# One token tile of eight looked up by products with the whole table, in turns of four groups

### Which function is being tuned?

```python
def _L0_ffn_ref(queries, Wq, bq, keys, w_down_embed, w_up_embed):
    ...
    s, idx = jax.lax.top_k(sub_scores, K)                # per token, head and half: 8 of 128
    ...
    indices = jnp.take_along_axis(all_idx, best_pos, axis=-1)   # 8 of 64 pairs: row a * 128 + b
    w_down = w_down_embed[indices]
    w_up = w_up_embed[indices]
    x = jnp.einsum('nd,nhkd->nhk', q_tok, w_down)
    x = jax.nn.gelu(x)
    vals = x * jax.nn.softmax(best_s, axis=-1)
    out = jnp.einsum('nhk,nhkd->nd', vals, w_up)
    return out.reshape(N, T, D)
```

### Which lines change?

The 43 token tiles are now taken in another way. After a group of one and its first tiles, 20 groups form five turns of four steps, named D, E, F and G. Of the eight tiles of a turn, seven go through the ring as before; the eighth ("dense") is computed without a gather. Its queries are multiplied with all 16384 rows of the lower table (`d_x`), ACT takes the gelu of every product (`d_gelu`) into `gs`, DVE builds one-hot matrices of the chosen rows and their softmax weights (`d_spots`), PE multiplies these to a weight for every table row and token (`d_w`), DVE multiplies `gs` by it (`d_weigh`), and PE multiplies the result with all rows of the upper table (`d_o`). The 16384 rows are worked off in two halves, one spread over the steps D and E, the other over E, F and G, and are loaded from DRAM in pieces of four times 128 rows. `d_x` reads the lower table transposed; it is transposed once at the start by PE (`table_turns`) and written to a DRAM buffer.

A step of D has one gathered tile (four units), E, F and G have two each (eight units). After the last turn come the steps 1, 2 and 3 without tiles. The code of a step is no longer one list of stages with conditions but one list for each engine and each kind of step, in which the stages are cut into pieces and mixed. The expert weights are no longer kept whole in SBUF: two experts' weights are held, and ACT issues the loads of the next but one, for every group. The experts use one PSUM bank (`X[0]`) in place of two, the dense tile has the other; the outputs have two buffers in place of four, and many other tiles share memory.

The diff, cut to its core:

```diff
+TURNS = GROUPS // 4
+HALF = EXP // 2
+CH = 4
+NCH = HALF // CH
+ROUND = 8
 UNITS = 4
 UR = HEADS * TOPK // UNITS
 QSUM = 384
 MAGIC = 0x5F3759DF
...
-        w1_s = sb("w1_s", [D, E, HID])
-        w2_s = sb("w2_s", [D, E, HB, D])
+        w1_b = sb("w1_b", [D, 2, HID])
+        w2_b = sb("w2_b", [D, 2, HB, D])
...
+        gs = sb("gs", [128, HALF, 128])
+        tb = sb("tb", [128, 4, CH, D])
+        hot1 = sb("hot1", [128, 2, ROUND // 2, EXP])
+        hot2 = sb("hot2", [128, 2, ROUND // 2, 2, HALF])
+        pick = sb("pick", [128, 3, HEADS * TOPK])
+        cols = sb("cols", [128, 2, 64])
+        own = sb("own", [128, 2, 64])
+        qd = sb("qd", [D, 128])
+        turned = nc.dram_tensor("turned", [2 * NCH * D, CH * EXP], F32, kind="Internal").ap()
...
+        def order(R, k):
+            return {"R": 0, "N": 1}[k] if k in "RN" else R * 4 + 2 + "DEFG".index(k) if k in "DEFG" else 4 * TURNS + 1 + int(k)
+        def units(R, k):
+            if k == "R":
+                return {5 + u: (0, u, 1, N) for u in range(UNITS)}
+            if k == "D":
+                return {2 + 2 * u: (R * 7 + 3, u, 2, 128) for u in range(UNITS)}
+            if k in "NEFG":
+                t = 1 if k == "N" else R * 7 + 4 + 2 * "EFG".index(k)
+                here = {1 + u: (t, u, 0, 128) for u in range(UNITS)}
+                here.update({5 + u: (t + 1, u, 1, 128) for u in range(UNITS)})
+                return here
+            return {}
+        def second(R, k):
...
+        def turn_steps(step, R, more):
+            step(R, "D", (R * 4, NB), (R * 4 - 1, R * 4, NB))
+            step(R, "E", (R * 4 + 1, NB), (R * 4, R * 4 - 2, NB))
+            step(R, "F", (R * 4 + 2, NB), (R * 4 + 1, R * 4 + 1, NB))
+            step(R, "G", (R * 4 + 3, NB), (R * 4 + 2, R * 4 + 3, NB), more)
+        def all_steps(eng, step):
+            step(0, "R", None, None)
+            step(0, "N", (0, REST), None)
+            step(0, "D", (1, NB), (0, 0, REST))
+            step(0, "E", None, (1, 1, NB))
+            step(0, "F", (2, NB), None)
+            step(0, "G", (3, NB), (2, 3, NB))
+            with eng.Fori(1, TURNS - 1) as R:
+                turn_steps(step, R, True)
+            turn_steps(step, TURNS - 1, False)
+            n = 4 * TURNS
+            step(TURNS, "1", (n, NB), (n - 1, n, NB))
+            step(TURNS, "2", (n + 1, NB), (n, n - 2, NB))
+            step(TURNS, "3", None, (n + 1, n + 1, NB))
         block = ctx.enter_context(nc.Block())
@@ -335,7 +417,7 @@
             def load_x(g, nb):
...
-            gather(0, 1, N, True)
-            with pool.Fori(1, GROUPS + 1) as g:
-                gather(g * 2 - 1, 0, 128, False)
-                gather(g * 2, 1, 128, False)
+            gather(0, 0, 1, N, True)
+            gather(1, 1, 0, 128, False)
+            gather(2, 2, 1, 128, False)
+            with pool.Fori(0, TURNS) as R:
+                gather(R * 7 + 3, R * 8 + 3, 2, 128, False)
+                gather(R * 7 + 4, R * 8 + 5, 0, 128, False)
+                gather(R * 7 + 5, R * 8 + 6, 1, 128, False)
+                gather(R * 7 + 6, R * 8 + 7, 0, 128, False)
+                gather(R * 7 + 7, R * 8 + 8, 1, 128, False)
+                gather(R * 7 + 8, R * 8 + 9, 0, 128, False)
+                gather(R * 7 + 9, R * 8 + 10, 1, 128, False)
...
-            def experts(g, nb, lo, hi):
+            def expert_pe(g, nb, i):
                 n = nb * N
...
+                if not (first(g) and i < 1):
+                    pe.wait_ge(x_out, g * USES + i)
...
+                        pe.wait_ge(w_in[e % 2], (g * (E // 2) + (e // 2 + 1)) * 32)
+                    for m in range(2):
+                        k = 2 * half + m
+                        ins = mm(X[0][:, m * n:m * n + n], w1_b[:, e % 2, k * D:(k + 1) * D], x, start=True, stop=True)
...
+            def table_turns():
+                for c in range(2 * NCH):
+                    pe.wait_ge(rows_in[c % 8], c // 8 * 16 + 16)
+                    if c >= 2:
+                        pe.wait_ge(rows_out, c - 1)
+                    for q in range(CH):
+                        ins = pe.transpose(X[c % 2][:, q * EXP:q * EXP + EXP], gs[:, 4 * (c % 8) + q, :], ident[:])
+                    ins.then_inc(rows_ps, 1)
+                pe.wait_ge(rows_out, 2 * NCH)
...
+            def d_x(R, half, lo, hi):
+                for c in range(lo, hi):
+                    if c == 0 and half == 0:
+                        pe.wait_ge(t_qrep, R * 8 + 5)
+                        if not first(R):
+                            pe.wait_ge(d_dve, R * 34)
+                    elif c == 0:
+                        pe.wait_ge(d_dve, R * 34 + 17)
                     else:
-                        pe.wait_ge(x_out, g * USES + (place["hidden", e, 1] + 1))
-                        for m in range(HB):
-                            ins = mm(X[i % 2][:, 0:n], w2_s[:, e, m, :], ht[:, e % 2, m, 0:n], start=(m == 0), stop=(m == HB - 1))
-                    ins.then_inc(x_ps, 1)
+                        pe.wait_ge(d_act, R * 33 + half * 17 + c)
+                    pe.wait_ge(d_tab[c % 4], loads(R, half, c))
+                    for q in range(CH):
+                        ins = mm(X[1][:, q * 128:q * 128 + 128], tb[:, c % 4, q, :], qd[:], start=True, stop=True)
+                    ins.then_inc(d_used, 1)
+            def d_w(R, half, lo, hi):
+                for r in range(lo, hi):
+                    pe.wait_ge(d_hot, R * 32 + half * 16 + r + 1)
+                    if r == 0:
+                        pe.wait_ge(d_act, R * 33 + 17 + half * 16)
+                    else:
+                        pe.wait_ge(d_dve, R * 34 + half * 17 + r)
+                    o = X[1][:, :].rearrange("p (i n) -> p n i", n=ROUND)
+                    for p in range(ROUND // 2):
+                        ins = mm(o[:, 2 * p:2 * p + 2, :], hot1[:, r % 2, p, :], hot2[:, r % 2, p, :, :], start=True, stop=True)
+                    ins.then_inc(d_ps, 1)
+            def d_o(R, half, lo, hi):
+                for c in range(lo, hi):
+                    if c == 0:
+                        pe.wait_ge(d_dve, R * 34 + half * 17 + 16)
+                    pe.wait_ge(d_tab[c % 4], loads(R, half, NCH + c))
+                    for q in range(CH):
+                        i = c * CH + q
+                        ins = mm(X[1][:, 0:D], gs[:, i, :], tb[:, c % 4, q, :], start=(i == 0), stop=(i == HALF - 1))
+                    ins.then_inc(d_used, 1)
             pe.wait_ge(consts, NCONST)
@@ -706,101 +1004,654 @@
             a_kv_of(0, REST)
             a_out(0, REST)
             t_turn(0, N)
...
+                elif k == "D":
+                    expert(2)
+                    expert(3)
+                    gates_out()
+                    t_turn(early[0], 128)
+                    expert(4)
+                    d_x(R, 0, 0, 1)
+                    early_scores(0, 1)
+                    early_scores(1, 2)
+                    expert(5)
+                    early_scores(2, 3)
+                    early_scores(3, 4)
+                    d_x(R, 0, 1, 2)
+                    expert(6)
+                    rows_of(a_tokens)
+                    d_x(R, 0, 2, 3)
+                    expert(7)
+                    expert(8)
...
+                    d_x(R, 0, 13, 14)
+                    per_batch(l_out, 2)
+                    routed(l_out2)
+                    expert(20)
+                    d_x(R, 0, 14, 15)
+                    sums(8)
+                    expert(21)
+                    d_x(R, 0, 15, 16)
+                    expert(22)
+                    turn_out()
+                    d_turn(R)
+                    expert(23)
+                    routed(route0)
+                    next_expert(0)
+                    d_w(R, 0, 0, 1)
+                    routed(route1)
+                    next_expert(1)
+                    d_w(R, 0, 1, 2)
+                    routed(route2)
+                elif k == "E":
...
+            def d_gelu(R, half, lo, hi):
+                for c in range(lo, hi):
+                    act.wait_ge(d_used, chunk(R, half, c) + 1)
+                    act.activation(gs[:, c * CH:c * CH + CH, :].rearrange("p a n -> p (a n)"), X[1][:, :], ACT.Gelu_apprx_tanh)\
+                        .then_inc(d_act, 1)
+                    i = half * NCH + c + 4
+                    if c + 4 < NCH:
+                        act.dma_start(tb[:, c % 4, :, :].rearrange("p a d -> p (a d)"), turned[i * D:i * D + D, :]).then_inc(d_tab[c % 4], 16)
+                    else:
+                        i = half * HALF + (c + 4 - NCH) * CH
+                        act.dma_start(tb[:, c % 4, :, :], table.rearrange("(a b) w -> a b w", b=EXP)[:, i:i + CH, D:ROW])\
+                            .then_inc(d_tab[c % 4], 16)
...
+                    f = (e + 2) % E
+                    act.dma_start(w1_b[:, e % 2, :], w1[:, f * HID:f * HID + HID]).then_inc(w_in[e % 2], 16)
```

(150 more changed lines are left out.)

2598 lines of the change are left out of this document (2140 added, 458 removed).

### What did one profiled run look like?

How to read it: one execution, slowest core, us unless ns; L and a number is a source line. 1 busy time by engine, 2 the same in 40 slices (tenths; PEclk the granted TensorE clock), 3 DMA queues, 4 the chain that set the end, 5 groups by cost and what they waited for, 6 DMA issues and landing times.

```text
span 3655.4 us, 49810 instructions
## 1 busy us (share of the span) xinstructions
PE 2671.7 (73%) x10589; PEld 1681.6 (46%) x10631; DVE 2141.2 (59%) x13273; ACT 1983.8 (54%) x5053; POOL 2627.3 (72%) x2772
## 2 busy tenths in 40 slices
PE   4455767777776877778787777778777777877588
PEld 2132545454454544445454444545454454545356
DVE  4355565565666556566656556665655666565542
ACT  1334465555556555555656555565655556565554
POOL 3777777777777777777777777777777777777730
PEclk7567778877888878788788788888877888887788
DMA  3233333333334333333333334333343333333320
GB/s 101 79 107 109 107 109 107 110 111 107 111 106 111 105 111 111 107 109 106 111 107 110 111 108 110 106 111 105 111 110 108 111 107 111 106 111 108 106 60 3
DMA packets 155456, 379.63 MB, mean 104 GB/s; under 512 B 50602, under 2 KB 66860, under 8 KB 154924
## 3 DMA queue, kind: packets, MB, share of 16 engines
q0 software_dynamic: 135168, 358.12, 34.5%
q1 hardware_dynamic: 20012, 19.10, 1.7%
HBM read 368.62 MB, written 2.79 MB: 102 GB/s over the span
## 4 chain that ended last, share of the span: by engine, by line
POOL 59%; issue 21%; PE 13%; DVE 4%; ACT 2%; DMA 1%; POOLq 0%; SPq 0%; DVEq 0%; ACTq 0%
POOL ring L456 59%; PE bank_u L533 2%; PE bank_x L679 2%; PE bank_s L524 2%; PE bank_l L609 1%; PE bank_l L617 1%; PE bank_l L605 1%; PE bank_x L675 1%; DVE ring L1214 1%; DMA ring<-in_table_dram,idx 1%; PE bank_l L571 1%; ACT ring L860 1%; ACT ht L921 1%; PE bank_l L584 0%; ACT vx L809 0%
## 5 line engine op out<-in xcount | busy, mean ns | idle before, releaser
L456 POOL DMA_INDIRECT ring<-in_table_dram,idx x2752 | 2624.8, 954 | 891.6 <-issue 888.9
L1214 DVE CUSTOM_DVE_ANT_0 ring<-ring,bank_q 128x128 f32<-128x128 f32 (+1 forms) x2752 | 587.1, 283 | 704.2 <-DMA ring<-in_table_dram,idx 634.5
L860 ACT ACTIVATE ring<-ring,vu 128x128 f32<-128x128 f32 (+1 forms) x2752 | 820.8, 388 | 84.8 <-DVE vu L1220 84.8
L533 PE MATMUL bank_u<-ring,ident 128*128 128x512 f32 (+1 forms) x1376 | 747.9, 694 | 106.5 <-ACT ring L860 106.5
L675 PE MATMUL bank_x<-z3t,w_s 128*128 128x255 f32 (+1 forms) x1408 | 436.9, 445 | 194.5 <-ACT ht L921 194.5
L921 ACT ACTIVATE ht<-bank_x,b_s 128x255 f32<-128x255 f32 (+1 forms) x704 | 289.8, 464 | 422.4 <-PE bank_x L675 420.7
L533 PEld LDWEIGHTS bank_u<-ring,ident 128*128 128x128 f32 (+1 forms) x1376 | 306.6, 229 | 451.6 <-issue 323.3
L675 PEld LDWEIGHTS bank_x<-z3t,w_s 128*128 128x128 f32 x1408 | 293.4, 221 | 300.2 <-ACT ht L921 217.9
L679 PE MATMUL bank_x<-ht,w_s 128*128 128x255 f32 (+1 forms) x1408 | 360.6, 402 | 21.9 <-ACT ht L921 21.9
L679 PEld LDWEIGHTS bank_x<-ht,w_s 128*128 128x128 f32 x1408 | 282.0, 206 | 78.5 <-ACT ht L921 37.7
L524 PE MATMUL bank_s<-ck,qt_s 128*128 128x512 f32 (+1 forms) x344 | 261.5, 853 | 22.1 <-ACT qt_s L809 13.3
(11 more groups left out here) (197 smaller groups left out, 3584.6 us busy)
## 6 DMA issues: line engine op xcount, KB each, us to landing
ring<-in_table_dram,idx POOLq DMA_INDIRECT x2752
w_s<-in_w_dram SPq DMA_DIRECT2D x2, 2048.0 KB
x_s<-in_xg_dram SPq DMA_DIRECT2D x21, 191.2 KB, 4.1
out_dram<-acc SPq DMA_DIRECT2D x21, 127.5 KB, 3.3
h1p<-h SPq DMA_DIRECT2D x43, 42.5 KB
h<-h2p SPq DMA_DIRECT2D x43, 42.5 KB
ring<-in_pq_w_dram SPq DMA_DIRECT2D x1, 512.0 KB, 3.6
ring<-in_pkeys_dram SPq DMA_DIRECT2D x1, 512.0 KB, 4.3
```

Of the source, the lines that this page charges most:

```text
L456: pool.indirect_dma_start(ring[0:rows, u, k, :], None, table, bass.IndirectOffsetOnAxis(ap=idx[0:rows, j, c:c + 1], axis=0)).then_inc(gath ...
L533: ins = mm(U[0:rows, :], ident[0:rows, 0:rows], ring[0:rows, u, 4 * c:4 * c + 4, D:ROW], start=(u == 0 and c == 0), stop=(u == UNITS - 1 a ...
L860: ins = act.activation(up, up, ACT.Copy, scale=vu[0:rows, u, k:k + 1])
L1214: ins = dve.tensor_tensor_reduce(w, w, qrep[r, j, :], 1.0, 0.0, ALU.mult, ALU.add, xu[r, k:k + 1])
```

### What were the times without the change?

| what | value |
|---|---|
| time, median of 3 | 3655.65 us (3655.44 to 3655.87) |
| the profiled execution | 3657.16 us |
| its span in the profile | 3655.4 us |
| busy: PE, PEld | 2671.7 us (73%), 1681.6 us (46%) |
| busy: DVE | 2141.2 us (59%) |
| busy: ACT | 1983.8 us (54%) |
| busy: POOL | 2627.3 us (72%), nearly all of it in 2752 indirect DMAs |
| chain that ended last | POOL 59%, issue 21%, PE 13%, DVE 4%, ACT 2%, DMA 1% |
| mean granted clock of PE | 0.802 of full speed |
| moved by DMA | 379.63 MB, mean 104 GB/s |

### What happened to the run time?

Slower: a run takes 2.9% more time than it did.

The changed kernel takes 3764.23 us (median of 8 executions, 3746.64 to 3771.73). The kernel before takes 3656.59 us beside it (median of 8). The ratio is 1.0286 [1.0264, 1.0307]: slower by 2.9%. The profiled execution after took 3768.05 us with a span of 3766.3 us, so the spans differ by 110.9 us; the granted clock of PE rose from 0.802 to 0.851.

The account below looks back on a forecast made before the run. POOL's gathers were taken to bound the kernel: 60 us ahead of them + 50 table transposition + 241 three first tiles + 3010 five turns + 205 tail = 3566 us, rounded to 3570, 8 in 10 between 3420 and 3740.

Parts of the forecast that it names:

- The pace: Whole kernel: POOL's gathers set the pace, 1.254 us each with the pause behind; removing five tiles takes 401 us off.
- Turns of 602 us: Five turns of steps D to G: 562 us of gathers plus 40 us of idle POOL each, 3010 us together.
- The price of the dense work: PE in each turn: about 384 products of 128 columns at 0.275 us, 106 us; PE needs about 580 us.
- The reason for the pause in D: Step D: DVE takes the fourth unit's dot products before choosing the next rows; some 20 us without gathers to fetch.
- The tail: Behind the last gather: one more step without gathers, 70 us by the pace of the end, 205 us in all.
- The start: Before the second tile: transposing the table comes before it can be chosen, an estimated 50 us of waiting.
- The rival: Turns: D takes 135 us, nearly full PE stretches E and G, turn 645 us, kernel 3780 us; slower given 0.30.

### Why was the prediction wrong?

**The main cause of the outcome.** The kernel became slower because the change took 400 us of gathers off and put 511 us on: POOL waits 332 us, of them 208 us in step D, where it had waited 2.7; the tail behind the last gather is 138 us longer; the gathers that stay cost 43 us more. Most of this comes with the new division into steps and not with the dense products: with all dense work left out the kernel still took 3689.31 us, 0.6% more than before.

**The pace (right before, wrong after).** I took POOL's gathers as the path, 1.254 us each, and the change as a shorter path. For the kernel before this holds: POOL never waited over 0.3 us between two tiles, 2.7 us in all. And the 400 us came off as predicted. But the path changed with the work. With half of the gathers taken out of the changed kernel's turns, 1400 us of POOL, its span was only 335 us shorter, and a turn still took 576 to 588 us, with 280 us of gathers in it. That is the pace of the other engines' lists, above the 562 us that seven tiles take on POOL; DVE waited only 42.6 us for fetched rows there.

**Why POOL stands still.** The lists and the gathers are each near 570 us per turn, but they do not match step by step, and the rows are known only one tile ahead. Step D has 80 us of gathers and 120 to 128 us of other work between the choice at its start and the choice at its end (109 us in the first turn), so POOL stands still for 29 to 48 us in every D, 208 us in five turns; E has 161 us of gathers and 165 us of lists; F and G have 161 us of gathers and 143 to 152 us of lists. The larger of each pair gives 123 + 165 + 161 + 161 = 610 us, not 562. Measured were 635 to 643 us for a turn, as much as eight gathered tiles took before (642.5); the remaining 30 us are longer gathers and small pauses outside D. That D's 125 us do not come from the gathers is shown by the run with half of them, 118 to 126 us. Without the dense work D took 126 to 130 us, so it is as long without that work. And with the dense work out and the experts on two PSUM banks again the pauses hardly moved, so the bank is not the reason either.

**Turns of 602 us (wrong, the largest miss).** The span was forecast 200 us too short: the five turns by 156 us, the tail by 69, less 25 us that were charged too much for the start. In the turn's sum I put 40 us of idle POOL, all in D, and the gathers at their old length. From the fourth tile's first gather to the last gather's end it makes 3166 us where I had 3010, 633 for a turn. The pause in D was right in size, 42 us a turn, and that was luck, since the reason was another. The step that failed is that the sum put at nothing some 22 us of pauses of 0.7 to 10.5 us at the other tiles and some 8 us by which the gathers of a turn got longer. With all dense work left out the pauses outside D fell by about 10 us a turn and the gathers from 971 to 957 ns (954 before), while the pauses in D stayed. So about half of the pauses outside D come with the dense work; where the other half comes from was not isolated.

**The price of the dense work (right, but not its effect).** The dense products took 114 us of PE a turn against the 106 forecast. I had put PE at 580 us for a turn, less if its clock rose; the granted clock was 0.88 to 0.91 in a turn, and PE was busy 536 us of 643. Without the dense products, which took 570 us in all, PE was busy only 330 us less, as the granted clock was then 0.790 in place of 0.851 and the same products took longer (the 512-column products that score the table's keys 785 in place of 707 ns on average).

**The reason for the pause in D (wrong).** I held that DVE would take the dot products of the fourth unit before it chose the next rows, and charged 20 us for choosing. In the trace of the changed kernel DVE started those products at 1678.65 us, 17 us after the tile's last gather had ended, since it was still at earlier pieces of its list, waits included; from there to the row numbers it took another 28 us. With the choice for the dense tile left out together with the dense work DVE was busy 15 us less in D, and the pause fell by 6 us: DVE has a part in it, not the whole. PE was busy for 45.55 of the 46.40 us of one pause, and for 78.99 of 82.30 with half of the gathers. With the dense work gone it was still busy for 109.8 us of a D of 130, at the lower clock, so no run took PE's load out of D, and it is neither shown nor ruled out as what sets D. Followed back from the choice at the end of D by the profile's releases, the chain lies on PE for 81 of 127 us in the third turn and 76 of 128 in the fourth, but for 40 of 120 in the second, with 57 on DVE: it changes hands. Which link is the longest stays open. With the choice put earlier in the lists the kernel took 3914.03 us, 4% more than the changed one, and in one D DVE then waited 14 us at a stretch for ACT.

**The tail (70 us added, 138 measured).** The extra step was priced nearly right: it takes 79 us. The other 59 us were not in the sum, some 35 of them in the last step. Experts with one PSUM bank and weights loaded anew for each group take 10.33 us each in the last step, where they took 3.84 us, and the step 67 us where it took some 32. Two banks in the last three steps won 26 us of the tail (248.1 against 273.9); an expert then took 6.36 us, 2.99 of them a wait for its weights. The step of the prediction that failed here is that the end would keep the pace of the end before; the change took from it both the second bank and the resident weights. No run gave the resident weights back, and the rest of the tail was not taken apart.

**The start (50 us charged, 19 measured).** The table's transposition made POOL wait 15 us before the second tile. The fourth tile began at 326.5 us, 19 us later than before (307.6). This error went the other way.

**The rival (right in size).** The way to the other side that I named, D of 135 us, E and G stretched by a PE that is nearly full, a turn of 645 us and 3780 us in all, is near what happened: 120 to 128 us in D, 170 to 174 in E, 168 to 173 in G, 635 to 643 us for a turn and 3764 us in all. That the dense work stretches E and G is borne out: without it they took 164 to 165 and 161 to 164 us, and F, which was not named, stayed at 169 to 171. PE was not nearly full there, 149 us of 174 in E and 135 of 170 in G. I gave the rival less than a third because the totals of the turn, 580 us of PE and 562 us of gathers, looked nearly even. Totals were the wrong view: the larger of the two had to be taken in each step.

### What carries over to other kernels?

When work is taken from an engine that sets the pace, price each step as the larger of what that engine still has there and of what the other engines' lists need by themselves, and only then add the steps up; two totals that look even over a turn say little when the work is uneven and the look-ahead is a single tile. How long the lists need by themselves can be measured: halve the work of the pacing engine and see which steps don't get shorter. Leaving work out of PE tells less than it seems to: here 570 us of products left out made PE only 330 us less busy, because the granted clock was lower and the other products took longer. And a buffer, a bank or a resident weight that was given up to make room is paid for where nothing else covers it, here in the tail.

### What did the runs show of the hardware that was not expected?

Some gathers took 1.25 to 1.41 us in place of 0.95. In the kernel after 185 of 2432 took over 1.05 us (92 of 2752 before), and 88 of these share time with DVE's multiplication of the one-hot matrices (line L2796, both operands in SBUF). POOL's timeline of the kernel after:

```profile
2494.92 0.95 POOL L669 DMA_INDIRECT ring<-in_table_dram,idx  x1 [0.30 <-issue]
2496.17 1.25 POOL L669 DMA_INDIRECT ring<-in_table_dram,idx  x1 [0.30 <-issue]
2497.73 0.95 POOL L669 DMA_INDIRECT ring<-in_table_dram,idx  x1 [0.30 <-issue]
2498.98 1.41 POOL L669 DMA_INDIRECT ring<-in_table_dram,idx  x1 [0.30 <-issue]
...
2503.20 1.39 POOL L669 DMA_INDIRECT ring<-in_table_dram,idx  x1 [0.30 <-issue]
```

DVE's timeline in the same stretch, the comparison before it and the multiplication:

```profile
2495.33 0.68 DVE L2793 TENSOR_TENSOR hot<-bank_q,cols 128x512 f32<-128x512 f32 x1
2495.93 0.68 DVE L2796 TENSOR_TENSOR hot<-found,own 128x512 f32<-128x512 f32 x1
2498.30 0.68 DVE L2793 TENSOR_TENSOR hot<-bank_q,cols 128x512 f32<-128x512 f32 x1
2498.89 0.68 DVE L2796 TENSOR_TENSOR hot<-found,own 128x512 f32<-128x512 f32 x1
```

The gather at 2496.17 us shares about 0.44 us with a multiplication and is 0.30 us longer than its neighbours; the one at 2498.98 us shares 0.59 us and is 0.46 us longer. The gather at 2497.73 us runs beside the comparison, which reads one operand from PSUM, and keeps its 0.95 us. The Trainium skill ("GPSIMD Engine Reference", section 1, Specifications) says that GpSimd's SBUF interfaces are shared with VectorE and contended by instructions with two SBUF inputs; this trace agrees, with 0.30 and 0.46 us. It holds over the whole trace: all 59 gathers that share more than 0.3 us with a multiplication and nothing with a comparison took over 1.05 us, 1.29 us on average; of the 56 for which it is the other way about one did, and their mean is 0.95 us. With all dense work left out the mean gather of the whole run was 957 ns, against 971 ns with it. No run changed the multiplication alone, and the other 97 long gathers have another cause, which was not looked for.

PE's mean granted clock went with its work: 0.790 with all dense work left out and 0.802 before, with PE busy 73% of the span in both, 0.851 after (81%), 0.892 with half of the gathers (86%). In the last step of the kernel after it was 0.50, the lower of the two levels (1.2 GHz of 2.4); there PE waited for ACT between the products of every expert, and 49.03 us of PE lay in 67.
